# A two-layer attention kernel: chosen rows of x weighed and scattered in DRAM instead of a change added in the last product, and three PSUM banks shared in the first layer

**Profiler page.** How to read it: one execution, slowest core, us unless ns; L and a number is a source line. 1 busy time by engine, 2 the same in 40 slices (tenths; PEclk the granted TensorE clock), 3 DMA queues, 4 the chain that set the end, 5 groups by cost and what they waited for, 6 DMA issues and landing times.

```text
span 2888.6 us, 33819 instructions
## 1 busy us (share of the span) xinstructions
PE 2750.3 (95%) x12176; PEld 2251.3 (78%) x12176; DVE 2053.9 (71%) x3259; ACT 1623.9 (56%) x1979; POOL 299.4 (10%) x150
## 2 busy tenths in 40 slices
PE   6999999999999999999999999999999977999998
PEld 5777887788778777887788778877887666888876
DVE  6788768876887788778877886778677667555551
ACT  4657646764676467646755675566556633344422
POOL 1001001000000000000000000010000111222111
PEclk9999999999999999999999999999999988999999
DMA  5422141213122312131213122312222252333312
GB/s 167 151 55 74 52 124 45 77 52 123 46 74 63 114 45 79 58 114 52 78 52 124 45 78 63 111 48 81 74 69 78 93 196 97 144 145 143 145 69 85
DMA packets 145125, 258.56 MB, mean 90 GB/s; under 512 B 51264, under 2 KB 51520, under 8 KB 144448
## 3 DMA queue, kind: packets, MB, share of 16 engines
q1 hardware_dynamic: 143680, 252.20, 27.7%
q0 software_dynamic: 1280, 4.20, 0.4%
HBM read 163.26 MB, written 58.98 MB: 77 GB/s over the span
## 4 chain that ended last, share of the span: by engine, by line
PE 74%; DVE 16%; issue 4%; DMA 2%; ACT 2%; POOL 1%; SPq 1%; POOLq 0%; ACTq 0%; DVEq 0%
PE tiles L370 8%; PE tiles L312 7%; PE tiles L313 7%; PE tiles L314 7%; PE tiles L410 6%; PE tiles L409 6%; DVE p_low L638 6%; PE tiles L1220 6%; PE tiles L393 6%; PE tiles L416 6%; PE tiles L389 5%; DVE row_max L622 5%; PE tiles L1287 4%; PE tiles L1229 2%; DVE q_low_max L651 1%
## 5 line engine op out<-in xcount | busy, mean ns | idle before, releaser
L622 DVE TENSOR_REDUCE row_max<-tiles 128x1 f32<-128x512 f32 x1014 | 695.9, 686 | 466.1 <-PE tiles L370 461.6
L486 ACT ACTIVATE p_high<-tiles 128x1024 fp32r<-128x1024 f32 x512 | 525.8, 1027 | 664.9 <-PE tiles L393 664.1
L638 DVE TENSOR_TENSOR p_low<-p_full,p_high 128x1024 fp32r<-128x1024 f32 x512 | 676.3, 1321 | 6.0 <-ACT p_full L489 5.2
L489 ACT ACTIVATE p_full<-tiles 128x1024 f32<-128x1024 f32 x512 | 521.4, 1018 | 0.0
L370 PE MATMUL tiles<-k_high_low,q_high_high 128*128 128x512 f32 x1014 | 442.8, 437 | 55.2 <-DVE row_max L622 53.8
L370 PEld LDWEIGHTS tiles<-k_high_low,q_high_high 128*128 128x128 f32 x1014 | 312.6, 308 | 163.5 <-DVE row_max L622 106.8
L409 PE MATMUL tiles<-p_high,v_high 128*128 128x512 f32 x1024 | 406.7, 397 | 0.6 <-ACT num_den L505 0.6
L410 PE MATMUL tiles<-p_high,v_low 128*128 128x512 f32 x1024 | 402.0, 393 | 0.0
L821 POOL TENSOR_TENSOR o_normed<-num_den,o_normed 64x1024 f32<-64x1024 f32 x64 | 166.3, 2598 | 2113.0 <-DMA o_normed<-rec_rows 2113.0
L393 PE MATMUL tiles<-q_low_max,k_high_one 65*128 65x512 f32 x1024 | 325.2, 398 | 1.4 <-DMA q_low_max<-row_max_top 1.4
L416 PE MATMUL tiles<-p_low,v_high 128*128 128x512 f32 x1024 | 323.3, 397 | 1.0 <-DVE p_low L638 1.0
(11 more groups left out here) (182 smaller groups left out, 3378.1 us busy)
## 6 DMA issues: line engine op xcount, KB each, us to landing
x_tiles<-in_x SPq DMA_DIRECT2D x64, 512.0 KB, 5.2
w_high<-w_split SPq DMA_DIRECT2D x126, 256.0 KB, 2.8
w_low<-w_split SPq DMA_DIRECT2D x126, 256.0 KB, 2.9
k_high_one<-k_high_low SPq DMA_DIRECT2D x128, 128.0 KB, 2.3
q_high_high<-q_high_high SPq DMA_DIRECT2D x128, 128.0 KB, 2.3
o_normed<-rec_rows SPq DMA_DIRECT2D x64, 256.0 KB, 3.7
x<-x_tiles SPq DMA_DIRECT2D x32, 512.0 KB, 3.9
x_full<-x SPq DMA_DIRECT2D x32, 512.0 KB, 5.9
```

The costliest lines, as they stand in the source:

```text
L486: nc.scalar.activation(ph[:, r, :], ring[:, r, :], ACT.Exp, scale=ATT_SCALE).then_inc(s_ph, 1)
L489: nc.scalar.activation(p32[:, r, :], ring[:, r, :], ACT.Exp, scale=ATT_SCALE).then_inc(s_p32, 1)
L622: nc.vector.reduce_max(mcol[:, h % 2, n, i:i + 1], pmax[:, :], AX_X).then_inc(s_mx, 1)
L638: tt(pl[:, r, :], p32[:, r, :], ph[:, r, :].bitcast(F32), ALU.subtract).then_inc(s_pl, 1)
```

**Timings so far.**

| | before |
|---|---|
| median of 3 runs | 2884.54 us (2883.26 to 2892.86) |
| the profiled execution, its own time | 2890.34 us |
| its span | 2888.6 us |
| TensorE matmul busy | 2750.3 us (95%) |
| TensorE weight load busy | 2251.3 us (78%) |
| VectorE busy | 2053.9 us (71%) |
| ScalarE busy | 1623.9 us (56%) |
| GpSimd busy | 299.4 us (10%) |
| DMA, mean | 90 GB/s |

**Computes.**

```python
# layer 0, x of [8, 512, 32*32]
h = group_norm(x); q, k, v = split(qkv_w @ h + qkv_b)          # 8 heads of 64
x = x + proj_w @ (softmax(q.T @ k / 8) @ v) + proj_b
# layer 1
q, kk, v = wq @ x, wk @ x, wv @ x
importance = nan_to_num(sum(x * x, axis=channels))
_, idx = top_k(importance, 256)
q_sel, k_sel, v_sel = (t[:, :, idx].T for t in (q, kk, v))      # [256, 512]
q_sel, k_sel = layer_norm(q_sel), layer_norm(k_sel)
attn = softmax(clip(nan_to_num(q_sel @ k_sel.T * 512 ** -0.5), -80, 80))
out = v; out[:, :, idx] = (attn @ v_sel).T                      # replaces the chosen columns
y = x + wo @ out
```

**Change tried.** In the second layer the weights of the attention act on the gathered rows of x themselves (`xrow`, `change`), and the weighed rows are scattered by an indirect DMA over their places in the token-major copy of x in DRAM (`scatter`, four copies instead of two). The whole copy is loaded back (`load_back`), turned to channels again (`turn_back`), split into parts by ScalarE and GpSimd, and multiplied once by the merged weight without a diagonal (`output`). VectorE adds x when it takes the output tile from PSUM (`y_tile`), where ScalarE copied it before. The units `g` and `st` are gone, and so are the last 8 products of each output tile. The rounds have a stage more: image i + 2 is turned, i + 1 gathered, i attended and i - 1 put out. The flags of the counts have a tile of their own. In the first layer the maxima and the projections share three banks, which a function hands out in the order of TensorE's work; a write waits for the reader of what its bank last held.

```diff
+BANKS = 3
+READ_BEHIND = dict(m=8, k=26, q=26, v=12, vt=28, o=26, g=22)
+def bank_events():
+    events, at, last = [], 0, {}
+    def take(e, closed=None):
+        if e not in last:
+            events.append((e, closed))
+        last[e] = at
+    for u in PROLOGUE:
+        at += 12
+        take(u)
+    for h in range(ALL_HEADS):
+        for s in range(STEPS):
+            block = max_tile(h, s)
+            at += 7
+            if block:
+                take(("m", *block, 0), before(h, s))
+            for u, parts in PARTS.get((h, s), []):
+                at += {"g": 1, "vt": 2}.get(u[0], 6 * len(parts))
+                take(u)
+            at += 5
+            if block:
+                take(("m", *block, 1))
+    for u in EPILOGUE:
+        at += 12
+        take(u)
+    return events, last
+def assign_banks():
+    events, end = bank_events()
+    until, holder, bank, had = [0] * BANKS, [None] * BANKS, {}, {}
+    for e, closed in events:
+        open_banks = [i for i in range(BANKS) if closed is None or holder[i] not in UNITS.get(closed, [])]
+        i = min(open_banks, key=lambda i: until[i])
+        bank[e], had[e] = i, holder[i]
+        until[i], holder[i] = end[e] + READ_BEHIND[e[0]], e
+    return bank, had
+BANK, HAD_BANK = assign_banks()
...
-    ring, pmax, pv = tiles[:, 0:2, :], tiles[:, 2, 0:HALF], tiles[:, 2, HALF:N]
-    fill2 = tiles[:, 3, :].rearrange("p (i n) -> p i n", i=2)
+    ring, pv = tiles[:, 0:2, :], tiles[:, 2, HALF:N]
+    banks = [tiles[:, 2, 0:HALF], tiles[:, 3, 0:HALF], tiles[:, 3, HALF:N]]
...
         def fill_free(u):
-            n = UNIT_ORDER.index(u)
-            if n < 2:
+            w = HAD_BANK[u]
+            if w is None:
                 return
-            w = UNIT_ORDER[n - 2]
-            if w[0] == "g":
+            if w[0] == "m":
+                pe.wait_ge(s_mx, max_count(*w[1:]))
+            elif w[0] == "g":
                 pe.wait_ge(s_gst, gst((w[1], "mean" if w[2] == 0 else "var")))
...
-            m = (h * NT + i) * 2 + n
-            if m > 0:
-                pe.wait_ge(s_mx, m)
+            fill_free(("m", h, i, n))
             first = (i // 4) * HALF + i % 4
-            mm(pmax[:, :], q1[:, q_slot(h), first:first + HALF - 3:4], k1[:, k_slot(h), n * HALF:(n + 1) * HALF],
+            mm(max_bank(h, i, n)[:, :], q1[:, q_slot(h), first:first + HALF - 3:4], k1[:, k_slot(h), n * HALF:(n + 1) * HALF],
                start=True, stop=True).then_inc(s_max, 1)
...
+def batch(b):
+    return b if 0 <= b < BATCH else None
 def batches_of(i):
-    return [b if 0 <= b < BATCH else None for b in (i + 1, i, i - 1)]
+    return [batch(b) for b in (i + 2, i + 1, i, i - 1)]
 BF16, U32 = mybir.dt.bfloat16, mybir.dt.uint32
-ROUNDS = range(-1, BATCH + 1)
+ROUNDS = range(-2, BATCH + 1)
 def round_order(i):
-    a, b, c = batches_of(i)
-    if i < 0:
-        return [("t", 0, a), ("t", 1, a), ("w", 0, a), ("t", 2, a), ("t", 3, a), ("w", 1, a), ("rows", a), ("o", 0, a),
-                ("o", 1, a), ("id", a), ("st", 0, a), ("st", 1, a), ("o", 2, a), ("xs", a)]
-    order = [("t", 0, a), ("t", 1, a), ("q", b), ("t", 2, a), ("t", 3, a), ("k", b), ("rows", a), ("qt", b), ("e", 0, c) if i else ("o", 3, b),
-             ("kt", b), ("g", b), ("s", b), ("e", 1, c), ("e", 2, c), ("at", b), ("id", a), ("e", 3, c),
-             ("st", 0, a), ("st", 1, a), ("u", b), ("xs", a)]
+    t, a, b, c = batches_of(i)
+    if i == -2:
+        order = [("t", 0, t), ("t", 1, t), ("w", 0, t), ("t", 2, t), ("t", 3, t), ("w", 1, t), ("rows", t), ("o", 0, t),
+                 ("o", 1, t), ("id", t)]
+    elif i == -1:
+        order = [("t", 0, t), ("t", 1, t), ("o", 2, a), ("xs", a), ("t", 2, t), ("t", 3, t), ("q", a), ("rows", t),
+                 ("k", a), ("o", 3, a)]
+    elif i == 0:
+        order = [("t", 0, t), ("t", 1, t), ("qt", b), ("kt", b), ("t", 2, t), ("t", 3, t), ("id", a), ("rows", t),
+                 ("xs", a), ("s", b), ("at", b), ("u", b), ("id", t)]
+    else:
+        order = [("q", b), ("t", 0, t), ("t", 1, t), ("k", b), ("t", 2, t), ("t", 3, t), ("x", 0, c), ("x", 1, c),
+                 ("qt", b), ("kt", b), ("rows", t), ("x", 2, c), ("x", 3, c), ("xs", a), ("s", b), ("e", 0, c),
+                 ("e", 1, c), ("at", b), ("e", 2, c), ("u", b), ("id", t), ("e", 3, c)]
     return [u for u in order if u[-1] is not None]
-SPLIT1 = ("qt", "kt", "g", "at", "u", "xs")
+SPLIT1 = ("qt", "kt", "at", "xs")
 UNITS1 = [u for i in ROUNDS for u in round_order(i)]
 SLOTS1 = 4
-HELD = dict(t=3, w=3, rows=8, q=4, k=4, s=3)
+HELD = dict(t=3, w=3, rows=12, q=4, k=4, s=3, x=3)
...
+            def turn_back(u):
+                _, c, b = u
+                out = free(u)
+                for n in range(NT):
+                    if c == 0 and n % (NT // 2) == 0:
+                        pe.wait_ge(s_back[n // (NT // 2)], 16 * (b + 1))
+                    done = tr(out[:, n * P:(n + 1) * P], back[n // (NT // 2)][:, n % (NT // 2), c * P:(c + 1) * P],
+                              ident[:, :])
+                done.then_inc(s_unit, 1)
             def output(u):
                 _, t, b = u
                 out = free(u)
-                pe.wait_ge(a_wd, 1)
-                pe.wait_ge(d_wd, 1)
+                pe.wait_ge(a_w, 2)
+                pe.wait_ge(d_w, 2)
                 for c in range(CT):
                     if t == 0:
                         pe.wait_ge(a_xh, CT * b + c + 1)
                         pe.wait_ge(p_xl, CT * b + c + 1)
                     for i, (a, w) in enumerate(((0, xh), (0, xl), (1, xh))):
-                        l = wd[:, a, c, :] if c == t else ww[a][:, c, t * P:(t + 1) * P]
                         for n in range(2):
-                            mm(out[:, n * HALF:(n + 1) * HALF], l, w[:, c, n * HALF:(n + 1) * HALF],
-                               start=(c == 0 and i == 0), stop=False)
-                if t == 0:
-                    pe.wait_ge(d_lo, lo(("u", b)))
-                    pe.wait_ge(a_hi, hi(("u", b)))
-                    pe.wait_ge(a_st, RT * (b + 1))
-                for r in range(RT):
-                    for a in range(2):
-                        for n in range(2):
-                            done = mm(out[:, n * HALF:(n + 1) * HALF], up[a][:, r, t * P:(t + 1) * P],
-                                      selt[b % 2][:, r, n * HALF:(n + 1) * HALF], start=False,
-                                      stop=(r == RT - 1 and a == 1))
+                            done = mm(out[:, n * HALF:(n + 1) * HALF], ww[a][:, c, t * P:(t + 1) * P],
+                                      w[:, c, n * HALF:(n + 1) * HALF], start=(c == 0 and i == 0),
+                                      stop=(c == CT - 1 and i == 2))
...
             def change(u):
                 out = free(u)
-                pe.wait_ge(d_lo, lo(("g", u[1])))
+                pe.wait_ge(a_row, u[1] + 1)
+                pe.wait_ge(d_row, u[1] + 1)
                 pe.wait_ge(d_lo, lo(("at", u[1])))
                 for r in range(RT):
                     for j in range(RT):
                         for i, (a, v) in enumerate(((0, 0), (0, 1), (1, 0))):
-                            done = mm(out[:, r * C:(r + 1) * C], a_t[:, a, j, r * P:(r + 1) * P], g_p[v][:, j, :],
+                            done = mm(out[:, r * C:(r + 1) * C], a_t[:, a, j, r * P:(r + 1) * P], xrow[v][:, j, :],
                                       start=(j == 0 and i == 0), stop=(j == RT - 1 and i == 2))
...
-            def turned(u):
-                _, r, b = u
+            def turned_back(u):
+                _, c, b = u
                 act.wait_ge(s_unit, unit(u))
-                act_(selt[b % 2][:, r, :], slot(u), ACT.Copy).then_inc(a_st, 1)
-            def y_tile(u):
-                _, t, b = u
-                m = CT * b + t
+                if b > 0:
+                    act.wait_ge(s_unit, unit(("e", CT - 1, b - 1)))
+                act_(xf[:, c, :], slot(u), ACT.Copy).then_inc(a_xf, 1)
+                act_(xh[:, c, :], slot(u), ACT.Copy).then_inc(a_xh, 1)
+            def rows_high(b):
+                for r in range(RT):
+                    act.wait_ge(s_gath[r], 16 * (b + 1))
+                if b > 0:
+                    act.wait_ge(s_unit, unit(("u", b - 1)))
+                act_(flat(xrow[0][:, :, :]), flat(xsel[:, :, :]), ACT.Copy).then_inc(a_row, 1)
+            def weighed(u):
+                b = u[1]
                 act.wait_ge(s_unit, unit(u))
-                if m > 1:
-                    act.wait_ge(s_out[t % 2], 16 * (m // 2))
-                else:
-                    act.wait_ge(*told["stored"](BATCH - 1, t))
-                act_(ys[:, t % 2, :], slot(u), ACT.Copy).then_inc(a_y, 1)
+                if b > 1:
+                    for r in range(RT):
+                        act.wait_ge(s_scat[r], 16 * (b - 1))
+                act_(flat(changed[b % 2][:, :, :]), slot(u), ACT.Copy).then_inc(a_z, 1)
...
-            def x_high(b, chunks):
-                if b > 0:
```

(260 more changed lines are left out.)

115 lines of the change are left out of this document (39 added, 76 removed).

**Estimate beforehand.** TensorE was taken to bound both layers where the change acts. About 35 us from the first layer and 18 us from the second made about 53 us, rounded up to 60 us: 2825 us, range 2783 to 2862.

**After the run.** The edit saved 2.9% of the run time.

The changed kernel takes 2801.15 us (median of 4 runs, 2800.42 to 2802.66) against 2884.43 us before: 83 us less, ratio 0.9706 (95% interval 0.9687 to 0.9725). The profiled execution has a span of 2798.7 us, against 2888.6 us. These are 90 us apart and not 83, because the profiled execution of the kernel before (2890.34 us) was 6 us above its median.

A forecast was written before the change was run, and what follows sets the result against it.

The forecast's parts named there:

- rounds that might be shorter: Second layer: the delayed round may fall nearer 57 us than 59, so the total of about 53 us was rounded to 60.
- The wait in the first layer: First layer: TensorE waits 51.1 us in 115 waits for the row maxima's one bank; three shared banks remove about 35 us.
- What comes after the wait: First layer: the rest of the wait stays because VectorE is late, and its low parts behind the maxima come later too.
- The rounds: Second layer: 11.2 us less TensorE work per image, mostly lost; steady round 59 us against 63.16, five worth 20 us.
- the last two, with no new image: Second layer: the two rounds without a new image become 10 us shorter each, 20 us together.
- ScalarE's queue of tokens and turned tiles: Second-layer rounds: eight ScalarE copies of about 1.02 us queue behind the tokens and ahead of the turned q and k.
- the delay of the chosen numbers: Second-layer rounds: ScalarE's copies for the turned tiles delay the softmax, the counts and the chosen numbers; no separate size given.
- The additional stage: Second layer's filling: one stage more, with little work for TensorE, costs 14 us.
- The end: Before the last output: about 20 us of idle TensorE, against outputs 7.6 us shorter and some existing ramp; net 8 us more.
- The second layer as a whole: Whole second layer: 20 + 20 - 14 - 8 = 18 us saved.

**Why the forecast had the direction right and the first layer's share too small.**

The main cause of the 83 us is the first layer. Three PSUM banks shared by row maxima and projections, put alone into the kernel before, saved 61 us (2823.1 against 2884.2 us). The second layer's change put in alone saved 21.5 us (2862.7 us). The forecast was 60 us, of which 35 us were to come from the first layer and 18 us from the second, with 7 us added for rounds that might be shorter.

**The wait in the first layer: right mechanism, term mis-sized.** The forecast took the profile's 51.1 us of TensorE idle in front of the row-maximum matmuls as the most that could be won, and 35 us as the likely part. 61 us came. So the step that was mis-sized is the price of a wait: the idle time in such a row is less than the wait costs. Here is one wait, in the kernel before; in each row start, length, and in brackets the idle time before it:

```profile
1034.06 0.39 PE L410 MATMUL tiles<-p_high,v_low 128*128 128x512 f32 x1
1034.28 0.68 DVE L622 TENSOR_REDUCE row_max<-tiles 128x1 f32<-128x512 f32 x1
1034.88 0.67 DVE L660 TENSOR_TENSOR v_low<-tiles,v_high 128x512 fp32r<-128x512 f32 x1
1035.01 0.31 PEld L370 LDWEIGHTS tiles<-k_high_low,q_high_high 128*128 128x128 f32 x1 [0.98 <-DVE row_max L622]
1035.01 0.62 PE L370 MATMUL tiles<-k_high_low,q_high_high 128*128 128x512 f32 x1 [0.56 <-DVE row_max L622]
1035.22 0.44 PEld L416 LDWEIGHTS tiles<-p_low,v_high 128*128 128x128 f32 x2
1035.47 0.62 PE L416 MATMUL tiles<-p_low,v_high 128*128 128x512 f32 x2
```

Matmuls that follow each other without a wait start 0.23 us apart, though each is shown 0.39 us long. Here 0.95 us pass from one start to the next, 0.72 us lost in front, of which 0.56 us are shown as idle. The waiting matmul is also 0.62 us long, and the next starts 0.46 us behind it, another 0.23 us: 0.95 us lost in all where the row says 0.56. The weight load (PEld) starts only with the waiting matmul, after 0.98 us of its own idle time, where in a stream it runs ahead. How much comes behind the wait depends on the matmul: in the changed kernel a projection that had waited was followed 0.31 us later, and a product with the low part of p 0.34 us later, against 0.46 us for a row-maximum matmul, whose weight load is also the longest (0.31 us against 0.19 us). Taken over the first layer, starts that come later than 0.3 us behind the one before, each counted less 0.23 us, lose 138.5 us in the kernel before and 75.0 us after the change; the matmul idle time over the same stretch is only 57 and 37 us. The difference of the losses, 63.5 us, is close to the 62 us by which the first layer became shorter. About 4 us of it lie in short stretches at the lower level of the granted clock, 17 us of them in the kernel before and 7 us in the changed one. The Trainium skill, in "Perfetto Trace Analysis", section "Identifying the Most-Contended Engine", says that the busy share of matmuls is no good measure of how near TensorE is to its limit, since they are pipelined, and that its share of the peak rate and the busy share of weight loads are to be read instead. The trace agrees: in the first layer matmuls were busy 97% of the time while 6% of it (138.5 of 2240.6 us) was lost, and the busy share of weight loads rose from 79% to 81% with the change.

**What comes after the wait: right.** The forecast said that VectorE stays late, and that part of the gain comes back at its low parts. After the change TensorE waits 15.7 us for the low part of p and 8.3 us for a projection's bank where it hardly waited for either before. This is less than what the shared banks freed.

**Why VectorE is late.** For part of it GpSimd is the reason. A low part of p takes VectorE 1.22 us alone and 2.06 us on average when GpSimd's normalising product runs meanwhile, up to 3.4 us, 53 us in all in the kernel before. With the product cut to 64 of 1024 columns the low parts took 1.22 us and the kernel 44 us less; the gain of the shared banks on top fell from 61 to 46 us. So sharing the banks buys slack for a late reader, and about 15 of the 61 us depend on GpSimd. The Trainium skill, in "SBUF — State Buffer", section "SBUF: two separate sides", says that VectorE and GpSimd share one port pair of SBUF as an exclusive lock, and that a VectorE operation with two SBUF inputs can be blocked for the whole of a GpSimd operation that reads SBUF. The trace agrees as far as it goes: the longest low parts, 3.4 us, are the 1.22 us of one alone and nearly the 2.4 to 2.6 us of a product. Where the rest of VectorE's lateness comes from stays open: with the product cut short and the old banks, late starts of row-maximum matmuls still cost 49 us, and its own low parts following each other fit that, but no run cut them.

**The rounds: right in kind, too cautious.** A round was forecast to lose 11.2 us of TensorE's work and to become 4 us shorter, 59 us instead of 63.16. It became about 7 us shorter: 55.9 us on average over six rounds. The first five rounds brought 36.5 us where 20 had been forecast; the last two, with no new image, brought 18.9 where 20 had been forecast. The forecast named the main cause of what is lost, ScalarE's queue of tokens and turned tiles. Leaving out one of its two copies per tile turned back took the round from 55.9 to 54.1 us and the kernel down by 15 us. Leaving out half of VectorE's new output adds changed the kernel's time by no more than its scatter, and a round by about 0.6 us in the trace. The forecast gave too much weight to the delay of the chosen numbers: TensorE waited only 1.7 us for them in three rounds together.

**The additional stage: too small.** The rounds have one stage more, and its filling was put at 14 us. From the end of the first layer to the first attention product it took 21 us longer (126.3 us against 105.4).

**The end: the sum right, its terms not.** Scatter, load back, turning and four low parts of GpSimd stand in a row before the last output. From the last attention product to the end it is 58.3 us instead of 51.0, 7 us more, where 8 had been forecast. But the forecast had about 20 us of idle TensorE in it, and 10.0 us were measured, against 6.2 us in the kernel before. The other 3 us are 32 transposes of 6.9 us together, less 16 products, 3.6 us, by which this stretch became shorter. That the sum came out is luck.

**The second layer as a whole: near, by errors that offset each other.** 18 us were forecast, with 7 us added for rounds that might be shorter. 21.5 us were measured for it alone, and 27 us lie between the traces. The rounds brought 15 us more than their terms, and the additional stage took 7 us of that back.

**What to carry to other kernels.**

Price a wait of TensorE by the distance between the starts of matmuls and not by the idle time in front of them: with matmuls shown 0.39 us long that can start every 0.23 us, a stall shown as 0.56 us cost 0.95 us. When the reader of a PSUM bank is late at times and not on average, let two kinds of work share the banks that each had for itself: here it was worth 61 us, with no bank added. In a pipelined loop, set what is removed from TensorE against the waits that it leaves and the stage that is added in filling and draining: of an estimated 89 us of work removed from eight images 27 us were left.

**What the runs showed of the hardware.**

- A subtraction on VectorE of 128 x 1024 float32 from SBUF takes 1.22 us, and up to 3.4 us beside a GpSimd product of 64 x 1024; the row maxima, read from PSUM, kept their 0.69 us throughout.
- At full granted clock a row-maximum matmul that had waited for its bank is shown 0.62 us long, a projection's 0.47 us and a product's with the low part of p 0.50 us, where those in a stream are shown with 0.39 us; the next one started 0.46, 0.31 and 0.34 us behind them instead of 0.23 us.
- An indirect scatter of 128 rows of 2 KB landed a median of 3.5 us behind its issue over the whole changed kernel, and a load of 1 MB behind it 7.9 us; in the last 99 us they took 2.8 and 7.1 us.
